# Forward spherical transform with a stationary longitude table, a DMA turn, and spectra kept on chip

**Profile.** The page is one execution under the profiler, slowest core; times in us unless marked ns, Lnnn a source line. Parts: engine busy times, 40 slices in busy tenths (PEclk is TensorE's granted clock), DMA queues, the critical chain, the costliest instruction groups (busy, mean ns, idle before and its releaser), DMA issues.

```text
span 972.4 us, 20697 instructions
## 1 busy us (share of the span) xinstructions
PE 799.3 (82%) x7254; PEld 577.4 (59%) x7254; DVE 589.9 (61%) x1829; ACT 513.1 (53%) x1098; POOL 393.9 (41%) x519
## 2 busy tenths in 40 slices
PE   1589999999995565555547999999999999999994
PEld 1388899989994454444434555555656555555541
DVE  5987798778511342333342677777767676777664
ACT  0688898889860120111121565555565555565662
POOL 1565555555500000000000455555655556565665
PEclk9589999999996786777777999999999999999996
DMA  9543553941976969999964358666676758665532
GB/s 367 182 145 126 163 165 135 107 196 17 233 331 187 393 232 417 400 400 400 349 175 114 125 210 286 230 242 221 244 260 236 246 210 276 237 240 201 187 135 105
DMA packets 106431, 221.92 MB, mean 228 GB/s; under 512 B 22806, under 2 KB 77590, under 8 KB 96022
## 3 DMA queue, kind: packets, MB, share of 16 engines
q1 hardware_dynamic: 106390, 221.39, 67.3%
HBM read 162.38 MB, written 58.98 MB: 228 GB/s over the span
## 4 chain that ended last, share of the span: by engine, by line
issue 31%; POOL 18%; PE 15%; ACT 13%; DMA 12%; DVE 8%; SPq 3%; POOLq 1%; ACTq 0%; DVEq 0%
POOL region_x L465 15%; DMA region_s<-spec_x 9%; ACT region_u L748 6%; ACT region_d L756 6%; PE ps L592 4%; PE ps L536 4%; DVE ln_st L935 3%; DVE gn_st L886 2%; POOL l_r L457 2%; PE ps L498 2%; PE ps L604 2%; PE ps L519 2%; SPq L302 2%; DVE region_l L1016 1%; DMA region_d<-spec_y 1%
## 5 line engine op out<-in xcount | busy, mean ns | idle before, releaser
L457 POOL TENSOR_TENSOR l_r<-l_w,minus_half 128x8 f32<-128x8 f32 x64 | 105.4, 1646 | 436.0 <-DVE l_w L927 436.0
L748 ACT ACTIVATE region_u<-ps,ln_r 128x128 f32<-128x128 f32 x512 | 166.9, 484 | 11.3 <-DVE ln_r L942 11.3
L816 ACT ACTIVATE region_x<-ps,gn_cur 128x1024 f32<-128x1024 f32 x64 | 71.2, 1113 | 165.2 <-PE ps L660 165.2
L465 POOL TENSOR_TENSOR region_x<-region_x,region_u 128x1024 f32<-128x1024 f32 x64 | 151.7, 2371 | 6.6 <-ACT region_x L838 6.6
L655 PE MATMUL ps<-region_u,skip_s 128*128 128x512 f32 x256 | 124.7, 610 | 12.3 <-DMA region_u<-spec_x 8.1
L519 PE MATMUL ps<-c_dft,region_u 128*128 128x128 f32 x1024 | 126.9, 279 | 7.5 <-ACT region_d L756 6.2
L1043 DVE TENSOR_TENSOR region_x<-ps,region_x 128x1024 f32<-128x1024 f32 x64 | 78.4, 1225 | 85.6 <-PE ps L701 85.6
L519 PEld LDWEIGHTS ps<-c_dft,region_u 128*128 128x128 f32 x1024 | 121.2, 192 | 10.4 <-ACT region_d L756 9.3
L935 DVE BATCH_NORM_STATS2 ln_st<-ps 128x6 f32<-128x128 f32 x512 | 109.7, 280 | 23.0 <-PE ps L498 20.7
L800 ACT ACTIVATE region_l<-ps 16x1152 f32<-16x1152 f32 (+1 forms) x32 | 34.1, 1067 | 160.5 <-PE ps L592 160.3
L1055 DVE BATCH_NORM_STATS2 l_st<-ps 128x6 f32<-128x128 f32 x512 | 107.6, 284 | 7.1 <-PE ps L673 5.8
(11 more groups left out here) (70 smaller groups left out, 1124.9 us busy)
## 6 DMA issues: line engine op xcount, KB each, us to landing
region_x<-in_w_spec SPq DMA_DIRECT2D x14, 4224.0 KB, 15.7
region_x<-in_x SPq DMA_DIRECT2D x32, 1024.0 KB, 4.8
region_u<-in_x SPq DMA_DIRECT2D x32, 1024.0 KB, 5.8
out_dram<-region_x SPq DMA_DIRECT2D x64, 512.0 KB, 3.2
spec_x<-region_u SPq DMA_DIRECT2D x64, 256.0 KB, 2.3
region_u<-spec_x SPq DMA_DIRECT2D x32, 512.0 KB, 7.0
spec_x<-region_s SPq DMA_DIRECT2D x32, 132.0 KB
region_u<-in_w_spec SPq DMA_DIRECT2D x1, 4224.0 KB, 14.0
```

The lines of the kernel that those rows point to most:

```text
L457: nc.gpsimd.tensor_tensor(l2_r[i % 2][:, :], l2_w[i % 2][:, 3, :], minus_half[:, :], ALU.pow)\
L465: nc.gpsimd.tensor_tensor(ob[i % 2], r2[i % 2], xb[:, k * STEP:(k + 1) * STEP], ALU.add)\
L748: ins = nc.scalar.activation(u[h][:, :, k * BATCH + t], banks(2 * (k % REGIONS), 2)[:, t * 128:(t + 1) * 128], ACT.Copy, scale=ln_r[k % RE ...
```

**Old kernel.**

| | before |
|---|---|
| median of 3 runs | 974.62 us |
| profiled execution | 974.18 us |
| its span | 972.4 us |
| granted TensorE clock, mean | 0.915 of 2.4 GHz |
| busy: TensorE / VectorE / ScalarE / GpSimd | 799.3 / 589.9 / 513.1 / 393.9 us |
| DMA moved | 221.92 MB, mean 228 GB/s |

**Task.**

```python
x = x + conv(gn(x))                       # gn: group norm, 32 groups of 4 channels
def conv(v):
    y  = layernorm_over_channels(v) * ln1_g + ln1_b
    xf = rfft(y, axis=-1) * (2*pi/128)                  # longitudes
    xf = einsum('bckm,mlk->bclm', xf, legendre)         # latitudes k -> degrees l
    yf = einsum('bihw,oihw->bohw', xf[:, :, :32, :32], w_spec)   # complex
    y  = irfft(einsum('bclm,mlk->bckm', pad(yf), legendre_inv))
    y  = gelu(y + conv1x1(v, skip_w, skip_b))
    z  = conv1x1(gelu(conv1x1(layernorm(y), fc1)), fc2)
    return gelu(y + z)
```

**Patch.** SBUF is laid out anew: four weight slots in one arena, in which the x buffers and other forward tiles lie too. A batch of 8 latitudes is copied unscaled, in two halves, with the latitudes outermost. GpSimd makes for each batch a DFT table scaled by that batch's reciprocal deviations; this table is now the stationary operand and the turned latitude moves, with two latitudes at a time going to two halves of the output partitions. A sample's DFT runs three batches behind its transposes. The results (components on partitions) are parked in DRAM batch by batch and read back with latitudes on partitions. The Legendre product of the sample works from there, four chunks at a time, with real and imaginary parts in two halves of the rows, and its results stay in `x_spec` on chip, from which the centring reads. Variance work is done for two batches at once. The load of the first sample for the inverse stage moves from the start of the product stage to its last four chunks.

```diff
+STATS = (2, 3, 3, 2, 3, 3)
+LAG = 3
+SLOTS = 4
 # sync engine: DMA
+            def park_waves(p, h, r):
+                sp.wait_ge(s_de, m + 1)
+                sp.dma_start(scratch[h if r >= LAG else 1 - h].rearrange("(p k q) -> p k q", k=BATCHES, q=HALF * C)
+                             [:, k, :], zf[(r - LAG) % 2]).then_inc(s_fo[(r - LAG) % 2], 16)
+            def turn_waves(p, h):
+                for e in range(2):
+                    sp.wait_ge(s_fo[e], 64 * (2 * p + h))
+                src = scratch[1 - h].rearrange("(p l c) -> p l c", p=128, c=C)
+                for half in range(2):
+                    for r in range(2):
+                        for e in range(2):
+                            sp.dma_start(zh[1 - h][to:to + 32, 16 * half:16 * half + 16, :],
+                                         src[k:k + 16, :, :].rearrange("k l c -> l k c")).then_inc(s_zh[half], 16)
-            def store_spectra(p, half):
...
-            def load_spectra(j, e, first):
...
-            load_weights(0, 0, None)
-            sp.wait_ge(s_dft, (B - 1) * WAVES)
-            load_weights(2, 2, None)
-            sp.wait_ge(s_tr, B * BATCHES)
-            load_weights(1, 1, None)
+                        if s == 1 and r % 2:
+                            load_piece(0, 0, r // 2)
+                        if s == B - 1 and 1 <= r <= 4:
+                            load_piece(1, 1, r - 1)
+                        if s == B - 1 and r >= 5:
+                            sp.wait_ge(s_tb, (B - 1) * BATCHES + 2 * (r - 5) + 2)
+                            load_piece(2, 2, r - 5)
...
+            sp.wait_ge(s_dft, TOTAL)
+            sp.wait_ge(s_xe, 2 * B - 2)
+            load_weights(3, 3)
+            sp.wait_ge(s_xe, 2 * B)
+            for j in range(SLOTS):
+                sp.wait_ge(s_mix, j + 1)
+                load_weights(j + SLOTS, j)
+                store_chunk(j, j % 2)
...
 # GpSimd
-                tt(w[:, 3, :], w[:, 2, :], quarter[:, :], ALU.mult).then_inc(s_lt, 1)      # 8 latitudes at once
+                tt(w[:, 2, :], w[:, 1, :], quarter[:, :], ALU.mult).then_inc(s_lt, 1)      # 16 latitudes at once
+            def scaled_table(m, a, r):
+                scale = ln_r[pair][:, BATCH * e:BATCH * e + BATCH]
+                nc.gpsimd.tensor_tensor(dft_s[e], c_dft[:, :].unsqueeze(1).broadcast_to([128, BATCH, COMP]),
+                                        scale.unsqueeze(2).broadcast_to([128, BATCH, COMP]), ALU.mult)\
+                    .then_inc(s_tab, 1)
 # TensorE
-            def longitudes(s, h, n):
-                for k in range(4):
-                    ins = nc.tensor.matmul(banks(6 + n % 2, 1)[:, k * 128:(k + 1) * 128].rearrange(...),
-                        u[h][:, c:c + 2, :].rearrange("p c h -> p (c h)"), wide, start=True, stop=True)
+            def longitudes(m, k):
+                for q in range(HALF):
+                    for e in range(2):
+                        lat = HALF * e + q
+                        ins = nc.tensor.matmul(banks(4 + k % 2, 1)[COMP * e:COMP * e + COMP, q * C:(q + 1) * C],
+                                               dft_s[k % 2][:, lat, :], u[k % 4][:, lat, :], start=True, stop=True)
-            def latitudes(s, n):                # 4 matmuls of 128 rows x 128 columns for 2 chunks
...
+            def latitudes(y, h, i):
+                for j in (2 * i, 2 * i + 1):
+                    for sel, (_, t0, terms) in enumerate(chunk_orders(j)):
+                        for r in range(2):
+                            rows = slice(64 * r, 64 * r + 64)
+                            ins = nc.tensor.matmul(banks(6 + r, 1)[:, at:at + terms], zh[h][rows, 2 * j + sel, :],
+                                                   c_leg[rows, j, t0:t0 + terms], start=True, stop=True)
+            def forward(p, h, on):
+                for r in range(BATCHES):
+                    if on(r):
+                        transposes(s * BATCHES + r, h, r)
...
+                    if on(r - LAG):
+                        longitudes(s * BATCHES + r - LAG, r - LAG)
+                    if r == 7 and on(-1, True):
+                        for i in range(2):
+                            latitudes(s - 1, 1 - h, i)
+                    if r in (1, 3, 5) and on(-2, True):
+                        for i in range(2):
+                            latitudes(s - 2, h, r + 1 + i)
 # ScalarE
-                for t in lats:
-                    ins = nc.scalar.activation(u[h][:, :, k * BATCH + t],
-                                               banks(2 * (k % REGIONS), 2)[:, t * 128:(t + 1) * 128], ACT.Copy,
-                                               scale=ln_r[k % REGIONS][:, t:t + 1])
+            def copy_half(n, k, e):
+                ins = nc.scalar.activation(u[k % 4][:, HALF * e:HALF * e + HALF, :].rearrange("p l c -> p (l c)"),
+                                           banks(2 * (k % 2) + e, 1), ACT.Copy)
+            def waves_out(p, h, r):
+                nc.scalar.activation(zf[k % 2], banks(4 + k % 2, 1), ACT.Copy).then_inc(s_de, 1)
+            def spectra_out(y, half):           # 8 chunks at once into x_spec
...
```

More of the change, by code:

```diff
@@ L67, in build @@
[L67 to L87, removed]
@@ new lines, in build @@
+        at = 3 * WEIGHTS
+        zh = [arena[:, at:at + COMP * C // 2].rearrange("p (k c) -> p k c", c=C),
+              extra[:, COMP * C // 2:COMP * C].rearrange("p (k c) -> p k c", c=C)]
+        at += COMP * C // 2
+        dft_s = [arena[:, at + s * BATCH * COMP:at + (s + 1) * BATCH * COMP].rearrange("p (l k) -> p l k", k=COMP)
+                 for s in range(2)]
+        at += 2 * BATCH * COMP
+        zf = [arena[:, at + s * HALF * C:at + (s + 1) * HALF * C] for s in range(2)]
+        assert at + 2 * HALF * C <= SLOTS * WEIGHTS
@@ new lines, in build @@
+        u = [extra[:, s * BATCH * C:(s + 1) * BATCH * C].rearrange("p (l c) -> p l c", c=C) for s in range(4)]
+        c_leg = extra[:, COMP * C:COMP * C + CHUNKS * TERMS].rearrange("p (j t) -> p j t", t=TERMS)
+        ys = [extra[:, s * 9 * C:(s + 1) * 9 * C] for s in range(2)]
+        at = 18 * C
+        xs = [extra[:, at + s * 24 * TERMS:at + (s + 1) * 24 * TERMS].rearrange("p (t k) -> p t k", k=24)
+              for s in range(2)]
+        assert at + 48 * TERMS <= COMP * C // 2
+        at = COMP * C // 2
@@ L231, in build, with over_samples, static, on @@
         ov = out.rearrange("b c h w -> b c (h w)")
-        def over_samples(engine, forward, before_loop=None):
+        def over_samples(engine, body):
+            def static(p, h):
+                def on(at, sample=False):
+                    return 0 <= 2 * p + h + at < B if sample else 0 <= (2 * p + h) * BATCHES + at < TOTAL
+                body(p, h, on)
             for h in range(2):
[L236 to L239, removed]
+                static(0, h)
+            with engine.Fori(1, PAIRS - 1) as p:
                 for h in range(2):
-                    forward(p, h, lambda d: True)
+                    body(p, h, lambda at, sample=False: True)
             for h in range(2):
[L243 to L248, removed]
+                static(PAIRS - 1, h)
+            for h in range(2):
+                static(PAIRS, h)
         block = ctx.enter_context(nc.Block())
@@ L254, in _ @@
         def _(sp):
[L255 to L260, removed]
-            def store_spectra(p, half):
[L263 to L270, removed]
+            scratch = [spec_x.rearrange("j c r s t -> (j c r s t)")[s * COMP * C * LAT:(s + 1) * COMP * C * LAT]
+                       for s in range(2)]
@@ L272, in _ @@
             for tile, src in first_loads:
                 sp.dma_start(tile[:, :], src).then_inc(s_first, 16)
-            for h in range(2):
-                load_sample(h, h, True)
+            for k in range(LOADS):
+                load_quarter(0, 0, k)
             for tile, src in const_loads:
                 sp.dma_start(tile[:, :], src).then_inc(s_const, 16)
[L278 to L284, removed]
@@ L287, in load_weights @@
[L287 to L290, removed]
-            def load_spectra(j, e, first):
-                if not first:
-                    sp.wait_ge(s_xs, j - 1)
-                sp.dma_start(xm[e], spec_x[j, :, :, :, :].rearrange("c r s t -> c r (s t)")).then_inc(s_xm[e], 16)
+            for k in range(LOADS):
+                load_quarter(1, 1, k)
@@ L297, in store_chunk @@
+            over_samples(sp, forward)
             def store_chunk(j, e):
@@ L327, in _ @@
+            with sp.Fori(1, CHUNKS // SLOTS - 1) as jj:
+                for e in range(SLOTS):
+                    j = SLOTS * jj + e
+                    sp.wait_ge(s_mix, j + 1)
+                    load_weights(j + SLOTS, e)
+                    store_chunk(j, e % 2)
+            j = CHUNKS - SLOTS
+            sp.dma_start(inv_p, inv_legendre).then_inc(s_ip, 16)
+            sp.wait_ge(s_mix, j + 1)
             for k in range(LOADS):
```

(226 more changed lines are left out.)

255 lines of the change are left out of this document (117 added, 138 removed).

**Outcome.** Run time went up by 1.2%.

The kernel with the change takes 987.36 us (median of 4 runs, 985.15 to 988.22), against 974.89 us before it: a ratio of 1.0125, 95% interval 1.0107 to 1.0144. It is slower by about 12.5 us, where 58 us less were forecast.

A forecast was written before the change was run, and what follows sets the result against it. GpSimd's 22.4 us plus variance-chain waits was taken to bound the forward stage, at 28 us a sample: turning ends at 245 us, product starts near 273, inverse at 441 instead of 499.6; 58 us saved, 917 us, between 895 and 946.

The forecast's parts named there:

- I take 28 us a sample: Forward stage: a sample takes 28 us instead of 30.9, so turning of latitudes ends at 245 us.
- GpSimd becomes the long one: Forward stage: GpSimd takes 22.4 us a sample plus waits on the variance chain; TensorE 24, VectorE 23.5.
- Parking, turning and x loads contend: Forward stage, slower case: DMA contention and TensorE clock near 0.80 give 37 us a sample, 989 us; slower has chance 0.04.
- The tail: End of forward stage: lag of three steps, DMA turn and Legendre take 28 us instead of 40; product starts near 273.
- The product stage: From near 273 to 441 us: twelve loads at 11.7 us, 8 before the first, about 20 for x load and last products.
- the inverse stage would not change: Inverse stage: itself unchanged, but begins at 441 us where it began at 499.6, so 58 us are saved.
- the two column halves of TensorE would overlap in the DFT: Forward-stage DFT: alternating column halves overlap, as four column groups do in the product; TensorE estimated at 24 us a sample.
- ScalarE was relieved: Forward stage: ScalarE gets wide contiguous copies instead of 64 strided ones a sample; no time given.

**Why the prediction was wrong.**

Of the forecast 917 us and the measured 987, 70 us lie apart. The main cause of the slower kernel is one wait that the prediction did not have. In the forward stage the DFT results of a batch go from a buffer of two places to DRAM through the same queue as the turn of the sample before. Once a sample in the middle of that stage, ScalarE waits 7 to 9 us for such a parking transfer, and in turn TensorE, VectorE and GpSimd wait for ScalarE. With four places in that buffer, and the same bytes in the same order, the kernel took 950.6 us and not 987.4, and ScalarE's waits for parking transfers fell from 68.1 to 17.4 us in all: the wait cost 36.8 us, and without it the change is 25 us faster than the kernel before.

Step by step, as the prediction put it:

- "I take 28 us a sample": this is the step that failed. It was made of 22.4 us of busy time of GpSimd "plus waits on the variance chain", and it put the wait for parking transfers at nothing. Over eight samples it was 34.4 us (23.2 to 298.7), so turning ended 54 us late. With four places turning ended at 254.6 us, 29.0 us a sample on average and 30.2 in the middle of the stage. So 44 of the 54 us are the parking wait; of the other 10, about 8 are a pace of over 28 us and 2 a later start.
- That "GpSimd becomes the long one" holds for the loop through it, not for its work. With four places GpSimd was busy 44.6 of 60 us, which is 22.4 us of a sample of 30.2, as forecast; the waits came to 7.7 us where 5.6 were allowed. TensorE, estimated at 24 us a sample, was busy 27.4, and VectorE 25.3 and not 23.5, so both were busier than GpSimd. Taking the reciprocal between the two halves of the statistics more than halved the waits of its tables and took 9.0 us off the kernel (950.6 to 941.6 us). Taking most of the x loads away in place of that left the period at 30 us.
- "Parking, turning and x loads contend" stood only in the sentence on the other side, with 37 us a sample and 989 us. The measured 36.2 us a sample and 987 us are close to it, but its mechanism is not what was found. The granted clock did fall, to 0.77 in 100 to 160 us, but with four places it was 0.89 there, so half of that fall went with the waits. And with most x loads cut, at a DMA share of 0.53, the kernel with two places still took 974.5 us. The buffer's depth and the order of the queue decide. That 37 and 989 lie so close is in good part luck.
- The tail, from the last transposes to the first centring, was to take 28 us in place of 40. It took 42.5 us, and 51 us with four places. In the kernel with the change TensorE was busy 36.9 of the 42.5 us, all of it at a granted clock of 0.50, while in the kernel before its tail ran at 0.91. The last Legendre groups took 7.0 us for 64 records where 32 had taken 1.95 at full clock. An estimate from such groups: at full clock the DFT and Legendre groups of the tail, 35.8 us, would take about 20. So the clock can be up to 16 us of the tail; that is an upper bound, as a faster TensorE would wait longer for the read of the last turn. TensorE had stood idle for 8.1 us just before the last transposes. With four places the clock was 0.58, and in addition TensorE waited 9.5 us for the read of the last turn, which was issued at 281.5 us, about 9 us after the last parking transfers, with weights issued ahead of those in the same queue. No run changed the tail alone, so how the 14 us divide is not shown.
- The product stage was to take 168 us from its first centring to the inverse and took 173.0, where it had taken 190.9. Two misses nearly cancel here: a chunk took 10.9 us (nine chunks from 385.2 to 483.0) and not 11.7, so twelve are 10 us cheaper, and what stands around them cost about 15 us more than the 28 put in. That the inverse stage would not change was right: 472.8 us before and 471.0 after.
- That the two column halves of TensorE would overlap in the DFT was right: 16 records took 1.09 us at full clock, where 24 had taken 2.92. ScalarE was relieved too, busy 23.4 of 60 us and not 50.9. As long as the parking wait set the pace, neither was worth anything.

So the sum was 54 us short for turning, 14 for the tail and 5 for the product stage, and it was 2 us too high in what follows.

**What to carry to other kernels.**

When work is moved into a round trip through DRAM, the busy time of the engines does not tell its cost: list the transfers in the order in which one queue issues them, and ask how long the smallest one waits behind the largest burst. The buffer that feeds it needs places for that whole time divided by the time of a batch (here about 14 us over 3.3 us, so four or five and not two), or the burst must be cut up among the steps. A low busy share on every engine and a run of equal waits once a period, as here of 6 to 10 us on four engines, pointed to one late release; find the one that waits for a transfer.

**What the hardware showed beyond what was expected.**

- The eight transfers of a turn, 256 KB each, took 5.5 to 9.1 us to issue on the sync engine in the kernel with the change, 0.7 to 1.1 us each. With most x loads cut and a DMA share near 0.55 it was still 5.0 to 6.8 us in the middle of the stage. A parking transfer of the same size issued alone took 0.32 us.
- The two-operand table of 128x512 on GpSimd took 1.04 us, less than half of the 2.37 us that a sum of 128x1024 took, and its variance operations on 16 columns 0.22 us each where 8 columns had taken 0.20: two batches at once nearly halve that work.
- Moving the turned latitudes past a stationary table of 64 columns, with two latitudes in two halves of the columns, TensorE was busy 84.8 us for 1,024 records where it had been busy 126.9, with records of the same 128 columns and at a lower granted clock.
